# Layer 0 of a four-layer graph network: the stacked score operand is copied within SBUF from the parts of q and k

### Which function is being tuned?

```python
    def _L0_gnn_ref(x, adj, Wqkv, bqkv, Wo, bo, ln1_g, ln1_b, W1, b1, W2, b2, ln2_g, ln2_b):
        ...
        allowed = (adj > 0) | (jnp.swapaxes(adj, 1, 2) > 0) | eye
        qkv = x @ Wqkv.T + bqkv
        q, k, v = jnp.split(qkv, 3, axis=-1)
        ...
        scale = 1.0 / np.sqrt(HEAD_DIM)
        scores = jnp.einsum('bhqd,bhkd->bhqk', q * scale, k)
        scores = jnp.where(allowed[:, None], scores, -jnp.inf)
        attn = jax.nn.softmax(scores, axis=-1)
        ctx = jnp.einsum('bhqk,bhkd->bhqd', attn, v)
        ...
    x = _layernorm(x + _L0_gnn_ref(x, adj, ...), axis=-1)
    x = _layernorm(x + _L1_gnn_ref(x, L1_gnn_adj, adj, L1_gnn_weight, L1_gnn_bias), axis=-1)
    x = _layernorm(x + _L2_gnn_ref(x, adj, L2_gnn_W, L2_gnn_a), axis=-1)
    x = _layernorm(x + _L3_gnn_ref(x, adj, L3_gnn_W, L3_gnn_b, L3_gnn_a), axis=-1)
    return x
```

### What does the change do?

The 0/1 matrices, the selections and the store to DRAM are gone. Each part of q and k is copied by DMAs from `parts` to `stack` within SBUF, separately for each group of four heads: q by the queue of SyncE, k by that of GpSimd, and the mid part of k for the first group by ScalarE's. The weights' columns are ordered so that one group's heads lie in 64 partitions. A score waits for all 16 copies of its group. The other loads are issued in another order, the tiles of graph 0 go half by half and group by group, and the tables of starts and engines are new.

```diff
-OPENING = [(2 * k + h, c) for k in range(G0 // 2) for c in range(2) for h in range(2)] + [(h, BLOCKS) for h in range(G0)]
-TILE_ORDER = [OPENING + [tile for tile in HALF_MAJOR if tile not in OPENING], HALF_MAJOR]
+TILE_ORDER = [HALF_MAJOR] * BATCH
...
-        def load_stack(engine, b, heads, products, loaded):
-
-            for n in products:
-                side, k = divmod(n, PRODUCTS)
-                part = (Q_PARTS, K_PARTS)[side][k]
-                engine.dma_start(stack[b][k * DH:(k + 1) * DH, side, heads], parts_d[b, side, part, :, heads])\
-                    .then_inc(loaded, 16)
...
+        def load_stack(engine, b, side, part, g, loaded):
+
+            for k, p in enumerate((Q_PARTS, K_PARTS)[side]):
+                if p == part:
+                    engine.dma_start(stack[b][k * DH:(k + 1) * DH, side, g * G0:(g + 1) * G0],
+                                     parts[g * P // GROUPS:(g + 1) * P // GROUPS, side, part]).then_inc(loaded[b][g], 16)
+
+        def part_ready(b, side, part):
+
+            return (hi_ready, mid_ready, lo_ready)[part][b], side + 1
+
+        def wait_stack(engine, b, g):
+
+            by_pool = PRODUCTS if b or g else PRODUCTS - K_PARTS.count(MID)
+            engine.wait_ge(stack_by_pool[b][g], 16 * by_pool)
+            engine.wait_ge(stack_loaded[b][g], 16 * (2 * PRODUCTS - by_pool))
...
         @block.sync
         def _(sp):
             sp.dma_start(first_s[:], first_w).then_inc(first_loaded, 16)
-            for b in range(BATCH):
-                for side in range(2):
-                    for part, ready in enumerate((hi_ready, mid_ready, lo_ready)):
-                        sp.wait_ge(ready[b], side + 1)
-                        sp.dma_start(parts_d[b, side, part].rearrange("d h i -> (d h) i"), parts[:, side, part])\
-                            .then_inc(parts_stored[b], 16)
-                sp.wait_ge(parts_stored[b], 16 * 2 * 3)
-                for heads, loaded in zip(STACK_HEADS[b], stack_loaded[b]):
-                    load_stack(sp, b, heads, range(2 * PRODUCTS if b else SHARED), loaded)
-                if b == 0:
-                    sp.dma_start(more_s[:], more_w).then_inc(more_loaded, 16)
-                    for k in range(BATCH):
-                        sp.dma_start(x_s[k][:], x[k].rearrange("(c p) d -> p c d", p=P)).then_inc(x_loaded[k], 16)
+            for part in (HI, MID, LO):
+                sp.wait_ge(*part_ready(0, 0, part))
+                load_stack(sp, 0, 0, part, 0, stack_loaded)
+            for part in (HI, MID, LO):
+                load_stack(sp, 0, 0, part, 1, stack_loaded)
+            sp.dma_start(x_s[0][:], x[0].rearrange("(c p) d -> p c d", p=P)).then_inc(x_loaded[0], 16)
+            sp.dma_start(more_s[:], more_w).then_inc(more_loaded, 16)
+            for part in (HI, MID, LO):
+                sp.wait_ge(*part_ready(1, 0, part))
+                for g in range(GROUPS):
+                    load_stack(sp, 1, 0, part, g, stack_loaded)
+            sp.dma_start(x_s[1][:], x[1].rearrange("(c p) d -> p c d", p=P)).then_inc(x_loaded[1], 16)
...
+            for part in (HI, LO):
+                pool.wait_ge(*part_ready(0, 1, part))
+                load_stack(pool, 0, 1, part, 0, stack_by_pool)
+            pool.wait_ge(*part_ready(0, 1, MID))
+            for part in (HI, MID, LO):
+                load_stack(pool, 0, 1, part, 1, stack_by_pool)
+            pool.dma_start(prep_s[:], prep_w).then_inc(prep_loaded, 16)
             pool.dma_start(xT_s[1][:], xT[1]).then_inc(xT_loaded[1], 16)
-            pool.dma_start(prep_s[:], prep_w).then_inc(prep_loaded, 16)
-            pool.wait_ge(parts_stored[0], 16 * 2 * 3)
-            load_stack(pool, 0, STACK_HEADS[0][0], range(SHARED, 2 * PRODUCTS), stack_shared)
...
+            def load_stack_step(b, part):
+                pool.wait_ge(*part_ready(b, 1, part))
+                for g in range(GROUPS):
+                    load_stack(pool, b, 1, part, g, stack_by_pool)
+
...
-            def select_step(b, j):
-
-                h, side = divmod(j, 2)
-                if j == 0:
-                    pe.wait_ge(select_ready, 2 * 3)
-                ps = begin(b, f"select{j}")
-                for part, ready in enumerate((hi_ready, mid_ready, lo_ready)):
-                    pe.wait_ge(ready[b], side + 1)
-                    ins = nc.tensor.matmul(ps[:], select[:, side, part, h].rearrange("p k d -> p (k d)"),
-                                           parts[:, side, part, :], start=(part == 0), stop=(part == 2))
-                ins.then_inc(work_done[b], 1)
...
-                starts = [heads.start for heads in STACK_HEADS[b]]
-                if c == 0 and h in starts:
-                    pe.wait_ge(*stack_ready(b, starts.index(h)))
-                    if b == 0:
-                        pe.wait_ge(stack_shared, 16 * (2 * PRODUCTS - SHARED))
-                elif c == 0 and b == 0 and h < G0:
-                    pe.wait_ge(*taken(b, f"select{2 * h}"))
-                    pe.wait_ge(*taken(b, f"select{2 * h + 1}"))
+                if c == 0 and h % G0 == 0:
+                    wait_stack(pe, b, h // G0)
...
-            act.wait_ge(select_cleared, 1)
-            for side in range(2):
-                for part in range(3):
-                    n, rows = rows_of(side, part)
-                    nc.scalar.activation(select[:, side, part, :, rows, :],
-                                         ident.rearrange("p (d h) -> p h d", d=DH)[:, 0:G0].unsqueeze(2)
-                                         .broadcast_to([P, G0, n, DH]), ACT.Copy).then_inc(select_ready, 1)
+            nc.scalar.activation(act_first[:], ident[:, 0:1], ACT.Copy)
...
-                nc.scalar.activation(parts[:, side, 1], qk_rest[:, side, :], ACT.Copy).then_inc(mid_ready[b], 1)
...
+                nc.scalar.activation(parts[:, side, MID], qk_rest[:, side, :], ACT.Copy).then_inc(mid_ready[b], 1)
+                if (b, side) == (0, 1):
+                    act.wait_ge(*part_ready(0, 1, MID))
+                    load_stack(act, 0, 1, MID, 0, stack_loaded)
```

More of the change, by code:

```diff
@@ L38 @@
 PRODUCTS = len(Q_PARTS)
+HI, MID, LO = range(3)
 assert PRODUCTS * DH == P and len(set(zip(Q_PARTS, K_PARTS))) == PRODUCTS
[L42 to L47, removed]
 T0 = H0 * C
@@ L53 @@
 TILES0 = BATCH * T0
-DEEP = 4
+DEEP, SCORE_BANKS = 4, 3
 TURNED_DEEP = 12
@@ L75 @@
     "qk_hi": {SCALAR: 0.65}, "qk_mid": {SCALAR: 0.55}, "qk_rest": {VECTOR: 0.7}, "qk_lo": {VECTOR: 0.63},
-    "b3w": {VECTOR: 0.2}, "prep": {TENSOR: 0.8}, "prep_out": {VECTOR: 1.0}, "qk": {TENSOR: 0.95}, "select": {TENSOR: 0.66}, "sym": {TENSOR: 0.52}, "load_adjT": {GPSIMD: 0.9}, "augment": {GPSIMD: 0.4}, "adj_sum": {GPSIMD: 6.0},
-    "select_out": {SCALAR: 0.52, VECTOR: 0.62}, "v": {TENSOR: 1.0},
+    "b3w": {VECTOR: 0.2}, "prep": {TENSOR: 0.8}, "prep_out": {VECTOR: 1.0}, "qk": {TENSOR: 0.95}, "sym": {TENSOR: 0.52}, "load_adjT": {GPSIMD: 0.9}, "load_stack": {GPSIMD: 2.6}, "augment": {GPSIMD: 0.4}, "adj_sum": {GPSIMD: 6.0},
+    "v": {TENSOR: 1.0},
     "v_out": {VECTOR: 0.6},
@@ L110, in block_norm @@
         return add("block_norm", b, (n, c), rstd, ("block_norm", b, (n, c - 1)) if c else None)
-    last_score, last_mask = None, None
+    last_score, last_mask, masked0 = None, None, []
     for b in range(BATCH):
@@ L122, in all_needs @@
         else:
-            biased = [add("bias0", b, 0, add("adj_sum", b, 0, ("residual0", 1, 0)))] * C
-        before = {}
+            biased = [add("bias0", b, 0, add("adj_sum", b, 0))] * C
+        before, loaded = {}, None
         for side in range(2):
             step = add("qk", b, side, ("qk", b, side - 1) if side else ("prep_out", 0, 0) if b else None)
-            free = ("select", 0, 2 * G0 - 1) if b else None
-            for stage in ("qk_hi", "qk_rest", "qk_mid", "qk_lo"):
-                step = before[stage] = add(stage, b, side, step, before.get(stage), free if stage == "qk_hi" else None)
+            for part, stage in zip((HI, None, MID, LO), ("qk_hi", "qk_rest", "qk_mid", "qk_lo")):
+                step = before[stage] = add(stage, b, side, step, before.get(stage))
+                if (b, side) == (1, 1) and part is not None:
+                    loaded = add("load_stack", b, part, step, loaded)
         if b == 0:
-            for j in range(2 * G0):
-                add("select_out", b, j, add("select", b, j, ("qk_lo", 0, j % 2), ("select", b, j - 1) if j else None))
             add("prep_out", b, 0, add("prep", b, 0, add("b3w", b, 0)))
@@ L137, in all_needs @@
             tile = (0, *head_block(b * T0 + t))
-            selected = [("select_out", b, 2 * tile[2] + side) for side in range(2) if b == 0 and tile[2] < G0]
-            last_score = add("score", b, tile, last_score, ("qk_lo", b, 1) if b and t == 0 else None, *selected)
+            bank = masked0[-SCORE_BANKS] if len(masked0) >= SCORE_BANKS else None
```

(85 more changed lines are left out.)

### What did one profiled run look like?

One profiled execution on the slowest core, in us unless ns is written; L12 is line 12 of the kernel. 1 busy time (PEld: TensorE's weight loads), 2 busy tenths in 40 slices (PEclk: granted clock), 3 DMA queues, 4 the chain that ended last, 5 costly groups with the idle time before them and its releaser, 6 DMA issues.

```text
span 210.4 us, 5337 instructions; the slowest of 8 cores (205.6 to 210.4 us)
## 1 busy us (share of the span) xinstructions
PE 185.3 (88%) x1805; PEld 137.1 (65%) x1805; DVE 175.3 (83%) x528; ACT 164.0 (78%) x341; POOL 49.6 (24%) x81
## 2 busy tenths in 40 slices
PE   7699989997999999699999899999988988576870
PEld 2347577775778987475498778554867767354750
DVE  6558978998999893996845699999899978799794
ACT  4768989997988994685543697259999999999950
POOL 8016000991102041310201323530020044001022
PEclk9999999999999999799999999999999999889696
DMA  3967999289940007000000000000000000000001
GB/s 100 145 185 114 189 179 262 62 108 138 134 167 0 0 11 94 5 2 3 0 0 3 0 0 5 0 0 3 2 0 5 0 0 3 25 2 5 0 23 55
DMA packets 8458, 10.64 MB, mean 51 GB/s; under 512 B 1296, under 2 KB 7184, under 8 KB 8432
## 3 DMA queue, kind: packets, MB, share of 16 engines
q1 hardware_dynamic: 5712, 7.02, 16.4%
q0 software_dynamic: 2432, 2.89, 9.7%
q10 hardware_dynamic: 288, 0.39, 0.5%
HBM read 10.30 MB, written 2.10 MB: 59 GB/s over the span
## 4 chain that ended last, share of the span: by engine, by line
PE 26%; DVE 20%; issue 18%; DMA 14%; ACT 12%; SPq 6%; POOL 2%; DVEq 1%; ACTq 0%; POOLq 0%
PE tr_ps L846 7%; DMA stack<-parts_d 6%; SPq L607 5%; DMA parts_d<-scratch 5%; PE work_ps L973 5%; DVE masked L1318 5%; ACT masked L1180 4%; DMA adjT_s<-adjT_in 4%; PE acc_ps L859 4%; ACT probs L1123 3%; PE work_ps L953 3%; DVE stats L1358 1%; DVE probsT L1324 1%; ACT rel_sums L1074 1%; POOL rstd L730 1%
## 5 line engine op out<-in xcount | busy, mean ns | idle before, releaser
L846 PE MATMUL tr_ps<-ident,probs 128*128 128x128 f32 x416 | 64.3, 282 | 8.2 <-ACT probs L1123 4.3
L846 PEld LDWEIGHTS tr_ps<-ident,probs 128*128 128x128 f32 x416 | 49.2, 145 | 21.4 <-ACT probs L1123 10.2
L1128 ACT ACTIVATE probsT<-tr_ps 128x512 f32<-128x512 f32 x68 | 39.4, 593 | 12.6 <-PE tr_ps L846 12.4
L1118 ACT ACTIVATE probs<-masked,negmax 128x512 f32<-128x512 f32 x64 | 43.5, 720 | 0.0
L1318 DVE CUSTOM_DVE_ANT_0 masked<-scores_ps,bias 128x512 f32<-128x512 f32 x51 | 34.5, 686 | 4.8 <-PE scores_ps L890 2.8
L1324 DVE COPY probsT<-tr_ps 128x512 f32<-128x512 f32 x36 | 24.5, 687 | 5.8 <-PE tr_ps L846 5.5
L1123 ACT ACTIVATE probs<-masked 128x512 f32<-128x512 f32 x40 | 28.6, 716 | 0.9
L730 POOL TENSOR_TENSOR rstd<-mv,half_neg 128x2 f32<-128x2 f32 x16 | 11.2, 700 | 76.4 <-DVE mv L1352 76.4
L973 PE MATMUL work_ps<-stack,y_parts 128*128 128x512 bf16 x96 | 23.8, 379 | 0.3 <-ACT y_parts L1167 0.3
L1180 ACT ACTIVATE masked<-masked,st 128x513 f32<-128x513 f32 x32 | 21.9, 716 | 0.2 <-DVE masked L1318 0.2
L737 POOL TENSOR_TENSOR rstd<-mv,half_neg 128x1 f32<-128x1 f32 x16 | 10.3, 648 | 46.7 <-DVE mv L1360 46.7
(11 more groups left out here) (207 smaller groups left out, 326.7 us busy)
## 6 DMA issues: line engine op xcount, KB each, us to landing
stack<-parts_d SPq DMA_DIRECT2D x42, 64.0 KB, 3.5
parts_d<-scratch SPq DMA_DIRECT2D x12, 128.0 KB, 6.1
adj_s<-adj_in POOLq DMA_DIRECT2D x2, 512.0 KB, 10.8
adjT_s<-adjT_in POOLq DMA_DIRECT2D x2, 512.0 KB, 12.3
rest_s<-rest_w_in SPq DMA_DIRECT2D x1, 901.0 KB, 6.3
more_s<-more_w_in SPq DMA_DIRECT2D x1, 578.0 KB, 11.1
x_s<-x_in SPq DMA_DIRECT2D x2, 256.0 KB, 15.3
out<-x_s SPq DMA_DIRECT2D x8, 64.0 KB, 1.6
```

What stands on the lines that cost most here:

```text
L846: ins = nc.tensor.transpose(tr[t % 2][:, c * P:(c + 1) * P], probs[:, t % DEEP, c * P:(c + 1) * P], ident[:])
L1118: nc.scalar.activation(probs[:, t % DEEP, :], masked[:, t % DEEP, 0:N], ACT.Exp, bias=negmax[:, t:t + 1], scale=-1.0).then_inc(exp_done, 1)
L1128: nc.scalar.activation(probsT[:, t % TURNED_DEEP], chunks(tr[t % 2]), ACT.Copy).then_inc(evac_act, 1)
```

### How long did it take before?

| | |
|---|---|
| time, median of 3 runs | 211.21 us (210.23 to 211.85) |
| profiled execution, span | 210.4 us on the slowest core (cores 205.6 to 210.4) |
| PE, TensorE matmul | 185.3 us busy, 88% |
| DVE, VectorE | 175.3 us, 83% |
| ACT, ScalarE | 164.0 us, 78% |
| POOL, GpSimd | 49.6 us, 24% |
| chain that ended last | PE 26%, DVE 20%, issue 18%, DMA 14%, ACT 12%, SP queue 6% |

### What was predicted before the run?

The start of layer 0 was taken as bound by a chain up to the first score, then from about 14 us by TensorE. Terms: -2.6 + 0.9 gives -1.7 us, and -1 us in graph 1: 208.5 us, 8 in 10 between 205.5 and 212.5.

### What happened to the run time?

New time over old: 1.0793, so slower.

The changed kernel takes 226.61 us (median of 4 runs, 226.01 to 228.96) where the kernel before took 211.53 us beside it (210.23 to 212.69): ratio 1.0793, 95% interval 1.0691 to 1.0894. Some runs fall in a slower state of the chip, as two of the changed kernel's four did, and the ratios in this document leave such runs out, so they can differ a little from the quotient of the medians. The kernel is 15 us slower; 208.5 us was forecast.

A forecast was written before the change was run, and what follows sets the result against it.

The forecast's parts named there:

- The first score at 14 to 14.5 us, 0.6 to 1.1 us late: Start of layer 0: the first score, waiting for sixteen copies landing after 3.6 us, comes 0.6 to 1.1 us later.
- The low part of k ready near 10.1 us: Start of layer 0: without ScalarE's six copies of 2.51 us, k's parts come some 1.1 us earlier, near 10.1 us.
- The second group of heads early enough: Layer 0, after the first group: the second group of heads should be there early enough; no size given.
- 2.6 us of TensorE from four selections: After the first score: four removed selections, 0.65 us each, save 2.6 us of TensorE where it has no slack.
- 1 us from the DRAM round trip of graph 1: Graph 1: the DRAM round trip, whose load at 47.11 is on the chain, goes; -1 us added for it.
- The other side: Start: colliding copies take 8.00 us, first score about 18.5 us, kernel about 213.5 us; slower by over 1%: 0.15.

### Why was the prediction wrong?

The changed kernel took 226.61 us where 208.5 us was forecast and 211.53 us was measured before the change. The main cause has two halves of about 8 us. The copies within SBUF: with 6 instead of 16 copies per group of four heads in graph 0 (whose scores then lack most of their products) the kernel took 211.77 us instead of 219.58. And one collision of VectorE with GpSimd: with GpSimd's sum of the two adjacency matrices of graph 1 ahead of the copies of that graph it took 219.04 instead of 226.61 us. With both removed it stands at 1.0029 of the time before.

- **The first score at 14 to 14.5 us, 0.6 to 1.1 us late: wrong, and this is the step that failed.** It came at 19.57 us, 6.2 us late. The forecast let a copy land 3.6 us after its issue, as the last load of graph 1's stacked operand had. In graph 0 the copies within SBUF took 5.3 us at the median and up to 9.4 us to land, with the DMA engines full (share 1.13 at 154 GB/s from 14 to 17 us). The forecast counted one copy's latency where 32 copies of 64 KB had to go through. When GpSimd issued the last parts 2.6 us sooner, the first score still came at 19.51 us; with the first group's 16 copies alone under way it came at 17.95; with 6 copies per group, which landed after 2.8 us at the median, at 14.95.
- **The low part of k ready near 10.1 us: wrong, at no cost.** The new order put a bias tile ahead of it, which waits for the adjacency, and it ended at 13.0 us. With it ahead of the bias tile it ended at 11.75, and the kernel took 226.28 us.
- **The second group of heads early enough: wrong.** It came at 27.32 us with 1.9 us of TensorE idle; before the change the operand that comes through DMA was first needed at 26.84 us, behind twelve tiles of the first group; now it is needed behind eight.
- **2.6 us of TensorE from four selections: the mechanism was right, the gain was eaten.** In the changed kernel TensorE lost that work but was idle from 14 to 19.6 us. With six copies per group the gain shows: from mask 1 to mask 9 (VectorE does one mask for each tile) the median core took 6.7 us, in the kernel before 9.1. But it had begun 1 us later, from mask 9 to mask 21 both took about 15 us, TensorE and VectorE being busy for 11.6 and 11.3 of the 12 us from 28 to 40, and at mask 33 the lead was 0.6 us.
- **1 us from the DRAM round trip of graph 1: not seen.** From mask 29 to mask 37, around the first tile of graph 1, the kernel with six copies took 9.1 us (46.8 to 55.9), the kernel before 9.0.
- **Not foreseen at all: a subtraction of 6.4 us.** The new plan puts the adjacency sum of graph 1 at 30.00 us and the subtraction that makes the low part of q at 30.03 us, on two engines that its model takes as independent. On the chip VectorE's subtraction, which reads two operands from SBUF, stood for 6.42 us beside GpSimd's additions, and TensorE, waiting for VectorE's next eviction, for 5.7 us. The Trainium skill, SBUF — State Buffer, "Who interferes with whom", says that a VectorE instruction with two SBUF inputs contends with a GpSimd instruction that reads SBUF; the trace agrees: 6.42 us beside the additions, 0.68 us with them moved away. In the kernel before, the additions ran beside masks and evictions that read PSUM, each at its 0.68 us, and the subtractions had been done at 32.5 us.
- **The other side was named but priced too low:** copies that collide with one another and with the adjacency load, a first score at about 18.5 us and 213.5 us in all. The score came 1 us later still; with the collision of VectorE and GpSimd removed the kernel took 219.04 us. The second group's copies were late too, so were the small weights queued behind them (VectorE waited 3.7 us for them in the changed kernel), and TensorE ran at a low clock behind these waits.
- **TensorE's clock, which the forecast left out,** fell to 0.50 from 20 to 24 us after the idle time. Kept up by idle matmuls for the first tiles it changed nothing (226.72 us), as the next wait was longer. Behind that second wait it cost time: the masks from 9 to 17 took 8.3 us on the cores that had 1.00 from 28 to 32 us and 9.4 to 10.8 us on the three that had 0.50 to 0.66. That no run kept the clock up there leaves its share of the copies' half an estimate from these cores, 1 to 2.5 us on the slowest.

Still open is which property of the copies sets their pace: their number, their bytes (the run with six copies cut both at once), their 1 KB rows, or the few partitions that each of them writes. Nor did a run move the other loads, 2.2 MB issued from 17 us on, away from the second group's copies. By the Trainium skill, SBUF — State Buffer, "Door 1: The DMA port swizzle", a transfer over 64 partitions, as one group's parts are, reaches 8 of 16 ports, with 196 GB/s measured at 1 MiB; with full engines 118 to 168 GB/s were seen here from 6 to 21 us (in the kernel with the low part of k first, the adjacency sum first and 17 idle matmuls), which lies below that, and no run here varied the partitions.

### What carries over to other kernels?

Price a set of transfers by what the DMA engines moved when they were full in the same kernel, and ask what else is in their queues; one transfer's landing time is the answer only when it travels alone. An operand that is replicated by DMA costs its replicas: 1 MB for each group of heads here, where the parts themselves are 0.38 MB. A wait at the start can cost twice, once as idle time and once as a low clock of TensorE behind it; cores of one execution that differ in the clock show the price. And after every reordering look for two-operand VectorE instructions that now lie beside GpSimd arithmetic; a planner that counts engines as independent will put them there.

### What did the runs show that was not expected?

The wait of VectorE can last through many GpSimd instructions or end after one. In the changed kernel the subtraction's record begins 0.23 us before the first addition's, and it ended only at 49.4 us, near the end of all eight. On all eight cores the two began within 0.3 us of each other, on five of them GpSimd first and on three VectorE, and either way the subtraction lasted until near the end of all eight (5.9 and 6.4 us). In the kernel with six copies per group the subtraction came in the middle of the same additions, here in the timelines of VectorE and GpSimd:

```profile
33.12 1.09 DVE L1222 TENSOR_TENSOR scratch<-scratch 128x512 bf16<-128x512 f32 x1
```

```profile
29.15 4.51 POOL L705 TENSOR_TENSOR bias<-adj_s,adjT_s 128x512 bf16<-128x512 bf16 x4 [12.57 <-DMA adjT_s<-adjT_in]
33.62 2.04 POOL L710 TENSOR_TENSOR bias<-bias,ident_h 128x128 bf16<-128x128 bf16 x4
```

It took 1.09 us (0.97 to 1.64 on the eight cores) and was through soon after the addition that it met. On two cores it took 0.97 and 1.06 us and the four additions 4.97 and 4.96 instead of 4.51, so there GpSimd took part of the wait. What decides between a short wait and a long one, no run tells. Second, when the copies of one group were alone on the DMA engines, these were full until 15 us, the share was 0.84, 0.30 and 0.00 in the three microseconds after that, and the last copy landed at 17.8 us: a full set is done only when its slowest piece is, some time after the engines have stopped being full.
